# Earlier query weights, extra products around the first statistics, and casts moved from VectorE to ScalarE in a transformer block

**Profiler page.** How to read it: one execution, slowest core, us unless ns; L and a number is a source line. 1 busy time by engine, 2 the same in 40 slices (tenths; PEclk the granted TensorE clock), 3 DMA queues, 4 the chain that set the end, 5 groups by cost and what they waited for, 6 DMA issues and landing times.

```text
span 1403.9 us, 18738 instructions; the slowest of 8 cores (1398.6 to 1403.9 us)
## 1 busy us (share of the span) xinstructions
PE 1375.7 (98%) x6536; PEld 628.0 (45%) x6536; DVE 619.9 (44%) x923; ACT 413.2 (29%) x658; POOL 249.7 (18%) x188
## 2 busy tenths in 40 slices
PE   5999999999999999999999999999999999999999
PEld 1444444444444444444444444444444444444444
DVE  4356657572563443453334345433524443452122
ACT  3444444442532221222222113222221321222211
POOL 2032221222050121022003202200320220032000
PEclk8999999999999999999999999999999999999999
DMA  9956334501799003001200300020030003001001
GB/s 188 198 95 120 66 77 100 106 1 61 112 188 195 1 1 151 1 0 61 90 1 1 150 1 1 39 113 1 0 148 3 1 15 136 0 1 60 0 1 60
DMA packets 18155, 89.32 MB, mean 64 GB/s; under 512 B 2304, under 2 KB 2320, under 8 KB 12944
## 3 DMA queue, kind: packets, MB, share of 16 engines
q0 software_dynamic: 4704, 31.48, 13.7%
q1 hardware_dynamic: 13360, 56.63, 11.9%
HBM read 92.30 MB, written 25.17 MB: 84 GB/s over the span
## 4 chain that ended last, share of the span: by engine, by line
PE 94%; DMA 2%; DVE 2%; issue 1%; ACT 0%; POOL 0%; SPq 0%; DVEq 0%; ACTq 0%; POOLq 0%
PE PB L482 32%; PE PB L469 31%; PE PB L367 14%; PE PB L433 8%; PE PB L353 4%; PE PB L337 2%; PE PB L376 1%; DMA m_sb<-m_raw 1%; DMA x1f<-xb 1%; DMA wq_sb<-wq 1%; DVE lnx L848 0%; PE PB L454 0%; SPq L1165 0%; PE PB L406 0%; POOL kacc L1056 0%
## 5 line engine op out<-in xcount | busy, mean ns | idle before, releaser
L482 PE MATMUL PB<-h,w 128*128 128x512 bf16 x2048 | 449.8, 379 | 0.0
L469 PE MATMUL PB<-ln,w_sb 128*128 128x512 bf16 x2016 | 440.3, 379 | 0.3 <-ACT h L672 0.3
L672 ACT ACTIVATE h<-PB,b1c_sb 128x512 bf16<-128x512 f32 x256 | 175.6, 687 | 555.3 <-PE PB L469 547.2
L482 PEld LDWEIGHTS PB<-h,w 128*128 128x128 bf16 x2048 | 200.3, 98 | 242.0 <-issue 1.8
L469 PEld LDWEIGHTS PB<-ln,w_sb 128*128 128x128 bf16 x2016 | 197.2, 98 | 238.4 <-issue 0.7
L970 DVE TENSOR_TENSOR x1b<-x1b,PB 128x512 f32<-128x512 f32 x96 | 66.0, 687 | 133.9 <-PE PB L482 133.8
L367 PE MATMUL PB<-wk_sb,lnx 128*128 128x512 bf16 x512 | 116.9, 383 | 2.2 <-DVE lnx L848 2.2
L367 PE MATMUL PB<-wv_sb,lnx 128*128 128x512 bf16 x512 | 115.6, 379 | 0.0
L433 PE MATMUL PB<-qz,m_sb 128*128 128x512 bf16 x512 | 111.8, 379 | 1.4 <-DMA m_sb<-m_raw 1.4
L970 DVE TENSOR_TENSOR x1a<-x1a,PB 128x512 f32<-128x512 f32 x96 | 66.0, 687 | 90.2 <-PE PB L482 90.2
L1056 POOL TENSOR_TENSOR kacc<-kacc,kt 128x1024 f32<-128x1024 f32 x31 | 68.4, 2207 | 209.5 <-ACT kt L621 209.2
(11 more groups left out here) (126 smaller groups left out, 908.8 us busy)
## 6 DMA issues: line engine op xcount, KB each, us to landing
w_sb<-w POOLq DMA_DIRECT2D x8, 1024.0 KB, 19.2
qz<-qsc SPq DMA_DIRECT2D x8, 1024.0 KB, 9.9
w<-w POOLq DMA_DIRECT2D x4, 2048.0 KB, 26.5
x1b<-xb SPq DMA_DIRECT2D x4, 2048.0 KB, 8.1
outb<-x1a SPq DMA_DIRECT2D x16, 512.0 KB, 3.1
outb<-x1b SPq DMA_DIRECT2D x15, 512.0 KB, 2.7
xa<-xb POOLq DMA_DIRECT2D x6, 1024.0 KB, 9.9
x1a<-xb SPq DMA_DIRECT2D x3, 2048.0 KB, 8.1
```

Of the source, the lines that this page charges most:

```text
L469: mm = T.matmul(PB[n % 2][:, :], w1_sb[:, w // 4, c, (w % 4) * 128:(w % 4 + 1) * 128], ln2[:, c, :], start=(c == 0), stop=(c == CK - 1))
L482: mm = T.matmul(PB[2 + m % 2][:, :], w2_sb[k][:, wl, d * 128:(d + 1) * 128], h[:, wl, :], start=(wl == 0), stop=(wl == QW - 1))
L672: A.activation(h[:, wl, :], PB[bank][:, :], AF.Relu, bias=b1c[:, QW * k + wl:QW * k + wl + 1]).then_inc(s_hev, 1)
```

**Timings so far.**

| what | value |
|---|---|
| median of 3 runs | 1404.67 us (1403.49 to 1404.75) |
| the profiled execution: its own time | 1404.98 us |
| the profiled execution: span of the slowest core | 1403.9 us (cores 1398.6 to 1403.9) |
| TensorE busy | 1375.7 us (98%) |
| VectorE busy | 619.9 us (44%) |
| ScalarE busy | 413.2 us (29%) |
| GpSimd busy | 249.7 us (18%) |
| TensorE's share of the chain that ended last | 94% |

**Reference program.**

```python
x = x + attn(layernorm(x), w_qkv, w_proj, b_proj)   # x: (8, 4096, 1024) f32
x = x + ffn(layernorm(x), w1, b1, w2, b2)

def attn(x, ...):                                   # 16 heads, D = 64
    q, k, v = split(x @ w_qkv.T, 3)                 # to (b, h, d, n)
    q = relu(q); k = relu(k)
    z = 1.0 / (einsum('bhd,bhdn->bhn', k.sum(-1), q) + eps)
    context = einsum('bhdn,bhen->bhde', v, k)
    out = einsum('bhde,bhen->bhdn', context, q) * z
    return out.reshape(B, N, C) @ w_proj.T + b_proj

def ffn(x, ...):                                    # width 4096
    return relu(x @ w1 + b1) @ w2 + b2
```

**Modification.** GpSimd asks for `wq` when tile 4 of block 0 has landed instead of tile 0 of block 1. The eight tiles of `wq` are requested with their first 768 columns only, and the other 256 columns of all eight follow as one transfer with a semaphore of its own, for which `qproj` of block 0 waits. TensorE does 32 products of 128 columns before the statistics of block 0 and 20 products of 512 columns behind them; they write bank 5, which nobody reads before `q_first` overwrites it. The eight casts of block 1 go from VectorE, where they stood between the tiles of `apply_direct(0)`, to ScalarE, each behind the square of the same tile, with a semaphore of their own.

```diff
--- before.py
+++ after.py
@@ -209,6 +209,7 @@
         s_ones = S("s_ones")
         s_cst = S("s_cst")
         s_wq = [S(f"s_wq{k}") for k in range(CK)]
+        s_wq_hi = S("s_wq_hi")
         s_wkv = [S(f"s_wkv{k}") for k in range(4)]
         s_w1 = S("s_w1")
         s_wp = S("s_wp")
@@ -216,6 +217,7 @@
         s_x0 = [S(f"s_x0_{k}") for k in range(CK)]
         s_x1f = [S(f"s_x1f_{k}") for k in range(CK)]
         s_cast = S("s_cast")
+        s_cast1 = S("s_cast1")
         s_xa = [S("s_xa0"), S("s_xa1")]
         s_sqp = S("s_sqp")
         s_sadd = S("s_sadd")
@@ -305,7 +307,7 @@
             def stats_tile(i, c):
                 if i >= 1:
                     T.wait_ge(s_rown, i)
-                T.wait_ge(s_cast, 8 * i + c + 1)
+                T.wait_ge(s_cast if i == 0 else s_cast1, c + 1)
                 T.matmul(PSX[:, :], onesA[:, :], xc0[:, c, :] if i == 0 else xa[:, 1, c, :],
                          start=(c == 0), stop=(c == CK - 1))
                 T.wait_ge(s_sqp, 8 * i + c + 1)
@@ -313,6 +315,11 @@
                               start=(c == 0), stop=(c == CK - 1))
                 if c == CK - 1:
                     mm.then_inc(s_mmst, 1)
+
+            def keep_busy(count, rhs, width):
+
+                for _ in range(count):
+                    T.matmul(PB[5][:, 0:width], onesA[:, :], rhs, start=True, stop=True)
 
             def stats(i):
                 T.wait_ge(s_shl, i - NPRE + 1)
@@ -346,6 +353,7 @@
                 g = gq(i, j)
                 T.wait_ge(s_lnx, 8 * i + 8)
                 if i == 0:
+                    T.wait_ge(s_wq_hi, 16)
                     T.wait_ge(s_rown, 2)
                 else:
                     T.wait_ge(s_gev, gfree(g))
@@ -485,8 +493,10 @@
                 mm.then_inc(s_mmf2, 1)
 
             T.wait_ge(s_ones, 1)
+            keep_busy(32, onesA[:, :], 128)
             for c in range(CK):
                 stats_tile(0, c)
+            keep_busy(20, xc0[:, CK - 1, :], NB)
             q_first(0)
             qproj(0, 6)
             qproj(0, 7)
@@ -572,6 +582,7 @@
                 else:
                     A.wait_ge(s_x1f[c], 16)
                     A.activation(sqp[:, 1, c, :], x1f[:, c, :], AF.Square).then_inc(s_sqp, 1)
+                    A.activation(xa[:, 1, c, :], x1f[:, c, :], AF.Copy).then_inc(s_cast1, 1)
 
             def square(i, c):
                 n = i - NPRE
@@ -768,13 +779,9 @@
             V = nc.vector
 
 
-            def cast(i, c):
-                if i == 0:
-                    V.wait_ge(s_x0[c], 16)
-                    V.tensor_copy(xc0[:, c, :], x0f[:, c, :]).then_inc(s_cast, 1)
-                else:
-                    V.wait_ge(s_x1f[c], 16)
-                    V.tensor_copy(xa[:, 1, c, :], x1f[:, c, :]).then_inc(s_cast, 1)
+            def cast(c):
+                V.wait_ge(s_x0[c], 16)
+                V.tensor_copy(xc0[:, c, :], x0f[:, c, :]).then_inc(s_cast, 1)
 
             def sums_of(i):
                 n = i - NPRE
@@ -829,8 +836,6 @@
                     if c + 1 < CK:
                         scale_direct(i, c + 1)
                     shift_direct(i, c)
-                    if i == 0:
-                        cast(1, c)
 
             def scale(i, c):
                 V.wait_ge(s_lnx, 8 * i + c - 1)
@@ -975,7 +980,7 @@
             V.memset(epsZ[:, :], EPS_Z)
             V.memset(epsA[:, :], EPS_LN).then_inc(s_ones, 1)
             for c in range(CK):
-                cast(0, c)
+                cast(c)
             rows(0)
             apply_direct(0)
             rows(1)
@@ -1085,9 +1090,10 @@
             G.dma_start(bprojc[:, :], bprojc_h.ap()).then_inc(s_cst, 16)
             G.dma_start(b1c[:, :], b1c_h.ap()).then_inc(s_cst, 16)
             G.dma_start(b2c[:, :], b2c_h.ap()).then_inc(s_cst, 16)
-            G.wait_ge(s_x1f[0], 16)
+            G.wait_ge(s_x0[4], 16)
             for c in range(CK):
-                G.dma_start(wq_sb[:, c, :], wq_d[:, c, :]).then_inc(s_wq[c], 16)
+                G.dma_start(wq_sb[:, c, 0:768], wq_d[:, c, 0:768]).then_inc(s_wq[c], 16)
+            G.dma_start(wq_sb[:, :, 768:C], wq_d[:, :, 768:C]).then_inc(s_wq_hi, 16)
             for jt in range(4):
                 G.dma_start((wk_sb if jt < 2 else wv_sb)[:, jt % 2, :, :],
                             wkv_d[jt, :, :, :]).then_inc(s_wkv[jt], 16)
```

**Forecast.** TensorE was taken as busy for 98% of the span, so only the opening could give time: 3.9 us from an earlier start plus 1.8 us from the clock, less 0.7 us for shared DMA, giving 1399.7 us, range 1398.3 to 1402.6.

**Effect.** Run time stayed within half a per cent, up by 0.37%.

The changed kernel is slower: 1410.16 us (median) against 1404.58 us before, a ratio of 1.0037 with a 95% interval of 1.0025 to 1.0049. One of the six executions behind that median ran in a slower state of the chip (1470.27 us, four cores at a lower clock), and the ratios here leave such executions out. The spans of the cores in the profiled execution are 1402.8 to 1409.3 us (mean 1406.0) where they were 1398.6 to 1403.9 us (mean 1401.7).

The account below looks back on a forecast made before the run.

Parts of the forecast that it names:

- The step that failed first: Opening: wq, requested at an estimated 11 us instead of 16.46 us, would be there at about 19 us after a 7.64 us transfer.
- the 1.8 us that the unread products were to bring: First twelve q products: 2.58 us at the higher clock instead of 4.41 us, through unread products in the gap before them.
- The q products would begin 3.9 us earlier, with `lnx` as the limit.: Opening: q products start at 20.45 us, when the first tile of lnx ends, instead of 24.33 us.
- 0.7 us off for the shared DMA engines: Opening: estimated deduction because wq now shares the DMA engines, already full at 1.07, with both x blocks.
- ScalarE's casts would not hold up block 1: Block 1: squares and casts take about 9 us from 17.76 us, ending near 27 us; last statistics wanted near 29 us.
- The way to the other side: Opening ends 3 us later, 1407.7 us: wq slows x tiles, statistics, normalisation and late wq columns wait; slower given 0.06.

**Why the prediction was wrong.**

The prediction was 1399.7 us, 5 us faster; the kernel became 5.2 to 5.6 us slower (5.6 us by the medians, 5.2 us by the ratio).

The step that failed first is the one that measured the opening by when the first tile of `wq` is there, and took off only 0.7 us because `wq` shares the DMA engines. The q products did begin earlier, and those of the first 768 columns ended 1.9 us earlier. But the opening was then decided by the last part of `wq`, for which TensorE stood still, and the k and v products began 2.3 us later. The second step that failed is the 1.8 us that the unread products were to bring: they cost some 2.5 us.

**The main cause.** The last 256 columns of `wq`, cut off and asked for as the last part, landed later than the whole of `wq` did before: the last packet of `wq` came at 40.6 us instead of 34.4 us (means of the eight cores). TensorE, done with its first products at 37.6 us, stood 3.4 us for it (1.8 to 5.3 us by core). On the four cores with the longest stops (3.7 to 5.3 us) the granted clock fell from 1.00 to 0.50 behind the stop, so that sixteen products took 5.3 instead of 3.6 us. The k and v products began at 59.2 us instead of 56.9 us. The part was late because of the transfers asked for right behind it, those of `wk` first, which were moved while it was still on its way. With `wk`, `wv` and what GpSimd asks for behind them held back until it had landed, the last packet came at 36.8 us, the wait was gone, and the time was 0.9996 of that before (0.9986 to 1.0006) instead of 1.0037. With the tiles of `wq` whole again it was 1.0015 (1.0005 to 1.0025), so the split cost 0.22%, some 3 us; with the request late it cost 0.13%, within the noise of the two ratios.

The split also made the packets smaller: 1,536 and 512 bytes instead of 2,048, beside 8,192 for `wk`. The small packets alone don't make the part late, since with the hold they landed at 36.8 us, where the early whole tiles landed at 37.0 us. Whether `wk` would hurt a last part of large packets as much was not tried.

**The second cause.** The unread products cost some 2.5 us instead of giving 1.8 us. Without them the changed kernel took 1.0019 instead of 1.0037 of the time before, and with whole tiles 0.9998 instead of 1.0015. In nearly every core of the kernels that have them, the fetch of a block of instructions (16,384 bytes) falls into the last store, and the tail, from the last VectorE instruction to the end, is 3.1 us instead of 2.2 us. That is 0.9 us of the 2.5 us. Some 0.5 us more lie between the folding of the context and the projection of the second pass (22.5 instead of 22.0 us between their first products, mean of the cores; 22.5 to 23.0 us in all kernels with the unread products, 22.0 to 22.1 us in those without), where no run took the cause apart; the rest of the 2.5 us is open.

With the hold, where the wait is gone, the k and v products begin 1.0 us earlier than before the change. So the opening gave 1.0 us of the 5 us forecast, and the longer way from there to the end (1347.1 instead of 1344.8 us, means of the cores) took it back.

Point by point:

- *The q products would begin 3.9 us earlier, with `lnx` as the limit.* They began 3.1 us earlier from slowest core to slowest core (21.2 instead of 24.3 us), but 1.5 us on the mean of the cores (21.6 instead of 23.1 us): the forecast started from a core that was late. The first transfer didn't keep its 7.64 us either; in company of the x block it took 10.1 us at the least on the slowest core, so `wq` was still what the first product waited for there. And an earlier first product isn't an earlier last one.
- *0.7 us off for the shared DMA engines.* This is the term that was wrong by most. The share of the engines was already 1.07 from 20 us and, in the kernel before, stayed between 0.99 and 1.13 until 60 us, so an earlier request could not bring all of `wq` earlier; it could only give `wq` the bandwidth of the second x block. That block's last packet came at 28.2 us instead of 20.6 us, and the last of `wq` no sooner. With whole tiles and the extra products, the early request took 1.0015 and the late one 1.0014 of the time before: the moment of the request was worth nothing. The sum looked only at the first tile, never at the last, and left out `wk`.
- *1.8 us from the clock.* The twenty wide products took 4.5 us on the slowest core, as forecast, and the first q products ran at the full clock there. But with the request late and whole they only moved the low stretch from the idle gap onto the q products: 4.9 us at the lower clock there, 3.6 us before. With the changed kernel's early start it was 2.1 us, most of it behind the new wait. What the forecast didn't see is the statistics of block 0: with the unread products the clock fell in them on seven of the eight cores, at 7.7 to 9.0 us, and on four of these the wide products, begun at the lower clock, took 5.7 to 6.1 us and ended at 21.1 to 21.7 us, with the first tile of `lnx` (21.0 to 21.5 us).
- *ScalarE's casts would not hold up block 1, and would end near 27 us; VectorE would be faster.* On the slowest core the last cast ended at 30.2 us, because the x tile came late and not because ScalarE was slow, and the products before the last statistics ran until 32.9 us without a wait for it. With only the casts and the early request the time was 0.9998 of that before. It gained nothing either, since it was `wq` and not VectorE that the q products waited for on the slowest core.
- *The way to the other side* (late x tiles, later normalisation, a wait for the late columns, 1407.7 us) named the wait that came. The normalisation hardly came later (first tile of `lnx` at 21.1 instead of 20.6 us, means). It was given too small a chance, because the size and order of the queued transfers weren't added up.

The Trainium skill, in "DMA: Bandwidth & Descriptors", section "Queues, rings and completion order", says that a DMA engine takes turns between the queues that have work for it. The turns aren't in the records, but the trace agrees in what follows from them: from 16 to 28 us the queue of `wq` took 72.3% and that of the x block 35.8% of the time of the engines on the slowest core, and both became slower (first tile of `wq` in 10.1 instead of 7.64 us; last packet of the x block at 28.2 instead of 20.6 us, means of the cores).

**What to carry to other kernels.**

Before moving a request earlier, look at the DMA share of the stretch: where the engines are full, an earlier request only changes who waits, and what counts is when the last byte of everything that is needed has moved. A part cut off and put last must still be kept clear of the next bulk transfer; one wait on the issuing engine was worth 0.4% here. Products added for the clock should be judged by the clock that the real ones get, and they lengthen the instruction stream, which can move a fetch to where it hurts.

**What the runs showed of the hardware.**

The fetch of instructions can hold up a store: with a packet of 16,384 bytes in the instruction queue beside it, a last store of 256 KB landed after 3.1 instead of 2.0 us. The packet fell there in 38 of the 40 cores of the kernels with 104 more instructions on TensorE (52 products with their weight loads) and in none of the 24 cores without; the two of the 40 without it had the short tail. The Trainium skill, in "Runtime: NRT & Kernel Launch", section "Instruction fetch mechanics", says that instructions come in blocks of 16 KiB by a DMA queue and that the cost is mostly hidden. The size agrees with the trace, but in a tail that waits for one store it isn't hidden.

The DMA engines of one core don't end a transfer together: with `wk` held back, their mean busy share sank from 0.95 to 0.09 between 32 and 38 us on the slowest core, while the last packets of `wq` still moved, until 37.8 us. The 512-byte packets of `wq` took 79 ns each, on the mean, once packets of `wk` ran beside them, and 64 ns with `wk` held back. That packets of `wk` run on the engines that are ahead, and take bandwidth from those behind, is inferred from the run that held them back; the records don't tell the packets of one engine from those of another.

The granted clock fell in the statistics of block 0, at 7.7 to 9.9 us, on 23 of the 40 cores of the kernels with the extra products, in which 32 narrow products end near 5 us and the statistics follow tile by tile; on the 24 cores of the kernels without them it never fell before 15.7 us. No run has the narrow products without the wide ones.
